# Depthwise matmuls on tiles of 64 rows by 32 columns, and the outputs' variance sums issued together with the next chunks' mean or variance sums

**Profiler page.** One profiled execution on the slowest core, in us unless ns is written; L12 is line 12 of the kernel. 1 busy time (PEld: TensorE's weight loads), 2 busy tenths in 40 slices (PEclk: granted clock), 3 DMA queues, 4 the chain that ended last, 5 costly groups with the idle time before them and its releaser, 6 DMA issues.

```text
span 666.7 us, 10990 instructions
## 1 busy us (share of the span) xinstructions
PE 617.3 (93%) x4084; PEld 328.5 (49%) x4084; DVE 478.6 (72%) x527; ACT 433.1 (65%) x940; POOL 97.8 (15%) x97
## 2 busy tenths in 40 slices
PE   2897899999999989999999999999999999998962
PEld 1632556555555345455556345455556355675210
DVE  2674488687957669649996669549886569398586
ACT  1446385958584956859594866859494876766661
POOL 3000020302030502122020312022020310000040
PEclk9679899999999999999999999999999999999995
DMA  9427886769648686379858565378538455674175
GB/s 200 68 47 156 172 191 159 148 148 190 151 94 174 133 205 163 85 194 209 212 120 203 103 163 165 87 195 214 141 85 212 94 131 159 168 209 110 28 187 145
DMA packets 86428, 100.33 MB, mean 150 GB/s; under 512 B 13604, under 2 KB 63336, under 8 KB 86376
## 3 DMA queue, kind: packets, MB, share of 16 engines
q1 hardware_dynamic: 85680, 99.19, 63.6%
q10 hardware_dynamic: 696, 0.45, 0.3%
HBM read 35.11 MB, written 12.58 MB: 72 GB/s over the span
## 4 chain that ended last, share of the span: by engine, by line
PE 76%; DVE 10%; ACT 5%; issue 3%; DMA 2%; SPq 2%; POOL 0%; ACTq 0%; DVEq 0%; POOLq 0%
PE slot L1129 23%; PE slot L1144 20%; PE stat L1111 7%; PE slot L1158 6%; PE slot L1187 6%; PE gs L1170 5%; PE slot L1123 3%; PE slot L1191 3%; DMA qkT<-in_L_conv_wv_dram 2%; DVE z L831 1%; SPq L361 1%; DVE vt L831 1%; DVE xs L831 1%; ACT Yq L597 1%; PE slot L1064 1%
## 5 line engine op out<-in xcount | busy, mean ns | idle before, releaser
L1144 PE MATMUL slot<-P,wdw 128*64 128x256 f32 x1536 | 178.8, 387 | 3.0 <-issue 3.0
L1129 PE MATMUL slot<-z,wT 64*128 64x512 f32 x768 | 178.9, 604 | 1.1 <-DVE z L823 0.7
L831 DVE SCALAR_TENSOR_TENSOR vt<-Yv,dw_v,vt 128x1024 f32<-128x1024 f32 x120 | 168.6, 1405 | 1.8
L1144 PEld LDWEIGHTS slot<-P,wdw 128*64 128x64 f32 x1536 | 108.6, 138 | 72.8 <-issue 24.2
L666 ACT ACTIVATE acc<-slot 128x1024 f32<-128x1024 f32 x48 | 49.3, 1026 | 102.2 <-PE slot L1144 102.2
L1129 PEld LDWEIGHTS slot<-z,wT 64*128 64x128 f32 x768 | 70.6, 187 | 84.8 <-issue 82.0
L831 DVE SCALAR_TENSOR_TENSOR vs<-Yv,dw_v,vs 128x1024 f32<-128x1024 f32 x56 | 71.6, 1278 | 10.6 <-ACT Yv L626 10.6
L472 POOL TENSOR_TENSOR gsum<-z 128x512 f32<-128x512 f32 x13 | 27.5, 2112 | 308.2 <-ACT z L531 308.2
L637 ACT ACTIVATE acc<-acc 128x256 f32<-128x256 f32 x168 | 68.0, 426 | 0.0
L597 ACT ACTIVATE Yq<-slot,bias 128x512 f32<-128x512 f32 x96 | 60.8, 693 | 0.0
L1158 PEld LDWEIGHTS slot<-ident,acc 128*128 128x128 f32 x384 | 41.9, 141 | 23.2 <-issue 22.1
(11 more groups left out here) (176 smaller groups left out, 661.7 us busy)
## 6 DMA issues: line engine op xcount, KB each, us to landing
P<-Yq SPq DMA_DIRECT2D x384, 132.0 KB, 3.2
z<-in_x_dram SPq DMA_DIRECT2D x30, 384.0 KB, 5.7
xr<-in_x_dram SPq DMA_DIRECT2D x26, 384.0 KB, 7.1
xs<-in_x_dram SPq DMA_DIRECT2D x24, 384.0 KB, 5.7
out_dram<-xr SPq DMA_DIRECT2D x24, 384.0 KB, 5.9
qkT<-in_x_dram SPq DMA_DIRECT2D x4, 384.0 KB, 6.5
out_dram<-qkT SPq DMA_DIRECT2D x4, 384.0 KB, 4.2
xr<-in_x_dram SPq DMA_DIRECT2D x6, 128.0 KB, 11.1
```

The source lines that it names most:

```text
L831: nc.vector.scalar_tensor_tensor(out=o, in0=src, scalar=wcol, in1=o, op0=ALU.mult, op1=ALU.add).then_inc(done if n == ROUNDS else step, 1)
L1129: last = nc.tensor.matmul(dst[:, HN * j:HN * j + HN], wT[half(j), g, 128 * t:128 * t + 128], zb[half(j), g, :], start=(g == 0), stop=(g == ...
L1144: last = nc.tensor.matmul(dst[64 * i:64 * i + 64, PX * p:PX * p + PX], wdw[:, NG * t + g, dd, :], P3[:, t, g, :].rearrange("p (a e) -> p a ...
```

**Timings so far.**

- time, median of 3 runs: 668.9 us (667.9 to 669.7)
- the profiled execution: its own time: 668.4 us
- its span in the profile: 666.7 us
- PE busy: 617.3 us (93%)
- PEld (weight loads) busy: 328.5 us (49%)
- DVE busy: 478.6 us (72%)
- ACT busy: 433.1 us (65%)
- POOL busy: 97.8 us (15%)
- main DMA queue, share of 16 engines: 63.6%
- mean granted TensorE clock: 0.97
- chain that ended last: PE 76%, DVE 10%, ACT 5%, issue 3%, DMA 2%

**Reference program.**

```python
g  = group_norm(x, groups=32, eps=1e-5)                # over 6 channels x 64 x 64
n  = layernorm_over_channels(g, eps=1e-5) * ln1_w + ln1_b
q, k, v = [depthwise3x3(conv1x1(n, w), dw) for w, dw in ((wq, dwq), (wk, dwk), (wv, dwv))]
q, k, v = [t.reshape(4, 8, 24, 4096) for t in (q, k, v)]
q, k = q / norm(q, axis=-1), k / norm(k, axis=-1)
attn = softmax(q @ k^T * scale, axis=-1)               # 24 x 24 per head
o  = (attn @ v).reshape(4, 192, 64, 64)
out = x + layernorm_over_channels(o, eps=1e-5) * ln2_w + ln2_b
```

**Patch.** The depthwise matmul of a group of 16 channels (128 rows by 64 columns) becomes two, each of 8 channels (64 rows by 32 columns), at tile positions (64h, 32k), h 0 or 1 and k 0 to 3; the two halves h write different PSUM banks. The layout of acc, the norms, the scaling matrix `dk` and the output pattern of the transposes follow this. For chunks 0 to 9, `ovar` is no longer a token of its own: in an odd step it goes with `var` (`vo`), in an even step with `mean` (`mo`). Such a token runs 64 x 64 matmuls on the two diagonal quadrants for the chunk's own sum (into `stat`) and on the two off-diagonal ones for the output's sum (into a ring slot, halves swapped); ScalarE then takes that sum from the slot in two halves. The factor of an even output is kept in `gsum` in place of `rstd2`. The work of the last outputs (chunks 10 to 15) is put in another order: `o0@10` comes one step earlier, chunks 14 and 15 are divided over the slots by `last_output`, and squares are taken ahead of copies. VectorE's order of `group_norm`, `center` and `finish` is changed a little.

```diff
     return d + 7 if 4 <= d + 7 < CH else None
 
 
-EVEN = "o0 o1 o2 d0 var d1 T0 d2 T1 c0 ovar T2 c1 c2 mean gram c3"
-ODD = "gm d0 var d1 gv T0 d2 ovar T1 c0 T2 c1 c2 mean gram c3 c4"
-SOFT = "n d0 rk var d1 at T0 d2 o0 T1 o1 c0 T2 o2 c1 mean c2 ovar gram c3"
+EVEN = "o0 o1 o2 d0 var d1 T0 d2 T1 c0 T2 c1 c2 mo gram c3"
+ODD = "gm d0 vo d1 gv T0 d2 T1 c0 T2 c1 c2 mean gram c3 c4"
+SOFT = "n d0 rk var d1 at T0 d2 o0 T1 o1 c0 T2 o2 c1 c2 mo gram c3"
 ORDERS = {
     -3: "mean",
     -2: "var@0 mean@1 c0 c1 c2 var@1 c3",
     -1: "c0 mean c1 c2 var@2 c3 c4",
     0: "d0 d1 T0 d2 T1 c0 T2 c1 c2 mean gram c3",
     CH - 2: "d0 d1 T0 d2 T1 T2",
-    CH - 1: "d0 gram@14 d1 T0 d2 T1 T2 gram",
-    CH: "n o0@10 rk o1@10 at o2@10",
-    CH + 1: "o0@12 ovar@10 o1@12 ovar@11 o2@12 o0@14 ovar@12 o1@14 ovar@13 o2@14 ovar@14 ovar@15",
+    CH - 1: "d0 gram@14 d1 T0 o0@10 d2 T1 T2 gram",
+    CH: "n o1@10 rk o2@10 at ovar@10",
+    CH + 1: "o0@12 ovar@11 o1@12 o2@12 o0@14 ovar@12 o1@14 ovar@13 o2@14 ovar@14 ovar@15",
 }
 
 
 def tokens(d):
+
...
         c = int(at) if at else usual
         if name == "c4" and c % 2 == 0:
             continue
+        if what in ("vo", "mo") and not in_range(d - 4):
+            what = {"vo": "var", "mo": "mean"}[what]
         if in_range(c) and (what not in ("gm", "gv") or gn_at(d)):
             found.append((what, n, c))
     return found
 
 
 STEPS = range(FIRST_STEP, LAST_STEP + 1)
-RING = [t for d in STEPS for t in tokens(d) if t[0] in ("o", "d", "T", "c")]
-STAT = [("gm", 0, 0), ("gv", 0, 0)] + [t for d in STEPS for t in tokens(d) if t[0] in ("var", "mean", "ovar", "gm", "gv")]
+RING = [t for d in STEPS for t in tokens(d) if t[0] in ("o", "d", "T", "c", "vo", "mo")]
+STAT = [("gm", 0, 0), ("gv", 0, 0)] + [t for d in STEPS for t in tokens(d)
+                                       if t[0] in ("var", "mean", "ovar", "gm", "gv", "vo", "mo")]
+
+
+def behind(tok):
+
...
-        wdw = sb("wdw", [128, 24, 2, 64])
+        wdw = sb("wdw", [128, 24, 2, 32])
         ident = sb("ident", [128, 128])
...
-        dk = osq[0:32, 1, 0:384].rearrange("p (u c) -> p u c", u=12)
+        dk = sb("dk", [32, 12, 32])
...
+        def last_square(i, g):
+            return late_sq[:, 1, 0:G3].rearrange("p a (i n) -> p i a n", i=2)[:, i, g]
+
...
         def out_rstd(q):
+            if q < CH - 6:
+                return rstd2[:, :] if q % 2 else gsum
             return {11: rstd[:, :], 12: gsum, 14: rstd[:, :], 15: gsum}.get(q, rstd2[:, :])
...
+            if what == "o" and c == CH - 6 and n == 2:
+                return o_copied, 1
+            if what == "o" and c == LATE_OUT and n == 2:
+                return o_copied, 2
+            if what in ("vo", "mo"):
+                return ln2_step, behind(RING[at]) + 1
...
+
+            def turned_out_factor(tok):
+
+                q, ps = behind(tok), slot_of(tok)
+                act.wait_ge(ovar_done, q + 1)
+                if q > 1:
+                    act.wait_ge(fin_done, q - 1)
+                if q % 2 == 0:
+                    act.wait_ge(mean_done, q + 8)
+                factor = out_rstd(q)
+                for j in range(2):
+                    last = nc.scalar.activation(factor[half(j)], ps[half(1 - j), 0:HN], ACT.Ln, bias=epsc[half(1 - j), 0:1])
+                last.then_inc(ln2_step, 1)
+                act.wait_ge(ln2_step, q + 1)
+                nc.scalar.activation(factor, factor, ACT.Exp, scale=-0.5).then_inc(r2_done, 1)
...
                     act.wait_ge(osum_half, q // 2 + 1)
                 nc.scalar.activation(square_of(q, g), ps[:, :], ACT.Square).then_inc(o_done, 1)
+
+            def last_evacuate(g, ps):
+
+                banks = last_banks(g)
+                for n, (i, gg) in enumerate(banks):
+                    last = nc.scalar.activation(last_square(i, gg), ps[:, HN * n:HN * n + HN], ACT.Square)
+                last.then_inc(o_done, 1)
+                for n, (i, gg) in enumerate(banks):
+                    last = nc.scalar.activation(out_pair(CH - 2)[:, i, gg], ps[:, HN * n:HN * n + HN], ACT.Copy,
+                                                scale=vec[:, gg, 2:3])
+                last.then_inc(o_copied, 1)
...
                         eps = 2 * dd - co + 1
                         for ro in range(2):
-                            m = 32 * co + CG * ro
-                            v = taps[:, :, ro, eps:eps + 1].to_broadcast([128, 24, CG])
-                            i = sel16[:, :].rearrange("p (o c) -> p o c", o=1).to_broadcast([128, 24, CG])
-                            last = nc.vector.tensor_tensor(wdw[:, :, dd, m:m + CG], v, i, ALU.mult)
+                            m = CG * co + C8 * ro
+                            for h in range(2):
+                                v = taps[half(h), :, ro, eps:eps + 1].to_broadcast([64, 24, C8])
+                                i = sel16[half(h), C8 * h:C8 * h + C8].rearrange("p (o c) -> p o c", o=1).to_broadcast([64, 24, C8])
+                                last = nc.vector.tensor_tensor(wdw[half(h), :, dd, m:m + C8], v, i, ALU.mult)
                 last.then_inc(setup_dve, 1)
...
+            def add_last_squares(i):
+
+                dve.wait_ge(o_done, out_n(CH - 2, 1 + i))
+                first = last_square(i, 0)
+                nc.vector.tensor_tensor(first, first, last_square(i, 1), ALU.add).then_inc(sq_half, 1)
+                dve.wait_ge(sq_half, i + 1)
+                nc.vector.tensor_tensor(first, first, last_square(i, 2), ALU.add).then_inc(osum_done, 1)
+
...
                         sum_squares(d + 2)
+                    if gn:
+                        for stage in range(1, 4):
+                            group_norm((d + 3) // 4, stage)
                     if stats_of(d):
                         statistics(stats_of(d))
                     tap_pair(d, 0)
                 if gn_at(d + 1):
                     group_norm((d + 4) // 4, 0)
-                if gn:
-                    group_norm((d + 3) // 4, 1)
                 if not soft:
                     tap_pair(d, 1)
                     if ln:
                         normalise(d + 2)
                 for n in range(1, ROUNDS + 1):
-                    if gn:
-                        if n in (1, 2):
-                            group_norm((d + 3) // 4, n + 1)
-                        if n in (4, 5):
-                            group_norm((d + 3) // 4, n)
+                    if gn and n in (2, 4):
+                        group_norm((d + 3) // 4, 3 + n // 2)
                     if d == CH - 1 and n == ROUNDS:
                         softmax(B - 1, 0)
                     if n > 1 or soft:
                         tap_pair(d, n)
-                if soft and in_range(d + 3):
+                if d % 2 == 0 and in_range(d + 3):
                     center(d + 3)
                 if 0 <= d - 4 < CH - 6:
                     finish(d - 4)
-                if not soft and in_range(d + 3):
+                if d % 2 == 1 and in_range(d + 3):
                     center(d + 3)
-            for stage in range(1, 8):
+            for stage in range(1, 6):
                 softmax(B - 1, stage)
-            for g in (1, 2):
-                add_squares(CH - 6, g)
-            for q in range(CH - 6, CH - 3):
...
-                finish(q)
+            add_squares(CH - 6, 1)
+            for stage in range(6, 8):
+                softmax(B - 1, stage)
+            finish(CH - 6)
+            add_squares(LATE_OUT, 1)
+            scale_output(CH - 5)
+            add_squares(LATE_OUT, 2)
+            add_residual(CH - 5)
+            finish(CH - 4)
             scale_output(CH - 3)
-            add_squares(CH - 2, 2)
+            add_last_squares(0)
             add_residual(CH - 3)
-            dve.wait_ge(ow_last, 1)
+            add_last_squares(1)
             finish(CH - 2)
             finish_by_groups(CH - 1)
 
...
+            def two_sums(tok, src, done):
+
+                q = behind(tok)
+                free, ring = stat_free(tok), slot_free(tok)
+                pe.wait_ge(free[0], free[1])
+                pe.wait_ge(ring[0], ring[1])
+                pe.wait_ge(osum_done, q // 2 + 1)
+                squares, dst = square_of(q - q % 2, 0)[:, HN * (q % 2):HN * (q % 2) + HN], slot_of(tok)
+                for j in range(2):
+                    last = nc.tensor.matmul(stat[half(j), :], mean_bd[half(j), half(j)], src[half(j)], start=True, stop=True,
+                                            tile_position=(64 * j, 64 * j))
+                last.then_inc(done, 1)
+                for j in range(2):
+                    last = nc.tensor.matmul(dst[half(1 - j), 0:HN], mean_bd[half(j), half(j)], squares[half(j)], start=True,
+                                            stop=True, tile_position=(64 * j, 64 * (1 - j)))
+                last.then_inc(ovar_done, 1)
...
                 dst = slot_of(tok)
-                for p in range(4):
+                for r in range(2):
```

(108 more changed lines are left out.)

5 lines of the change are left out of this document (3 added, 2 removed).

**After the run.**

| | before | after |
|---|---|---|
| time, median | 668.6 us | 623.8 us (622.0 to 625.8) |
| span of the profiled execution | 666.7 us | 621.7 us |
| PE busy | 617.3 us (93%) | 542.4 us (87%) |
| DVE busy | 478.6 us (72%) | 487.7 us (78%) |
| ACT busy | 433.1 us (65%) | 436.0 us (70%) |

A forecast was written before the change was run, and what follows sets the result against it. TensorE was taken to bound the middle until another engine is full; 668.9 us less 80 (70 from depthwise tiles, 10 from joint sums), plus 25 of new waits, less 2 in the tail, gave 612 us, range 594 to 635.

The forecast's parts named there:

- the first term: Depthwise tokens in the middle: narrow tiles take 2.2 us for 3.67, 1.45 us less, 48 times, 70 us off TensorE.
- the give-back: New waits as VectorE and ScalarE follow a fixed order over three slots: 1.5 us in each of 16 steps, 25 us.
- the last: Tail: the reordered work there gains 2 us.
- The first holds: Middle of the kernel before: TensorE bounds it, busy for all of the 100 us from 400 to 500 us.
- The second holds in kind: Steps after the change: VectorE busy about 90%, ScalarE 85%, so not all of the 80 us reaches the end.
- a surcharge read from 64 by 64 tiles: Depthwise tokens: four 64x64 tiles run 17% over a perfect quarter, so 2.2 us a token is taken, not 1.84.
- Its rival: Depthwise tokens: narrow tiles don't overlap fully, 60 ns a record, 3.8 us a token; near 675 us; chance of slower 0.04.
- The joint sums, predicted 10 us: Sums over channels on TensorE: joint sums take away about 1.05 us each, ten times, so 10 us.
- This step of the prediction: Tail: the reordered tail was put at 2 us of gain.

The follow-up runs named there:

- run 17: The text given names no such run, and gives no change, time or ratio for it.

**Why the prediction held, and which of its terms were off.**

The prediction was 612 us (594 to 635) and the time is 623.8 us, against 668.6 before. Its four terms were 70 us off TensorE by narrow depthwise tiles, 10 us by joint sums, 25 us given back as new waits, and 2 us gained in the tail. The total came out near by luck in part: the first term was too small, the give-back too small as well and put down to the wrong place, and the last had the wrong sign.

**What bounds the kernel.** The prediction said that TensorE bounds the middle of the kernel before, from the first depthwise token to the last gram products, and that behind the change two other engines would be nearly full, VectorE at 90% and ScalarE at 85%, and make it wait. The first holds. The second holds in kind and is the main thing here, though the two are busy for 83% and 78% of the middle: they don't fill up, their fixed order makes single waits. The narrow tiles and joint sums took 80 us off TensorE's busy time in the middle, and 32 us of that came back as idle time, because part of the pace passed to chains that run through VectorE. With two of the nine taps of VectorE's depthwise work cut to one row of sixteen (some 52 to 56 us less VectorE time), the kernel before stayed at 668.4 us, and the kernel after fell from 623.8 to 596.7 us. With half of the remaining depthwise matmuls left out, the kernel after did not get faster (627.0 us), at a lower granted clock (0.93 in the middle for 0.98). The share of the chain that ended last says the same: PE 76% and DVE 10% before, PE 38% and DVE 33% after.

**The depthwise tokens, predicted 2.2 us for 3.67.** They take 1.96 us, and the depthwise matmuls 98.0 us for 178.8: 80.8 us, not 70. Eight tiles of 64 by 32 share the array nearly as well as two of 128 by 64 did: half of 3.67 us, 1.84, would be perfect. The prediction had added a surcharge read from 64 by 64 tiles (136 ns a record, which is 18 to 19% over a perfect quarter of 115 ns and not 17%); the narrow tiles have 7%. Its rival, that the narrow tiles don't overlap and take 60 ns a record, did not come (the 675 us given for it had no sum behind it): a record takes 31 ns. The Trainium skill, TensorE: Matmul & The Clock Gate, section "Measured speedup vs the span model", tells of the same kind of packing, with speedups of 3.07 for four row tiles and 10.6 for sixteen small ones. The trace here agrees in kind, with 1.87 of a possible 2 over the tiling of before.

**The joint sums, predicted 10 us.** A pair of sums takes 1.02 us, as one did. All sums over channels took TensorE 40.8 us in the middle before and about 31 after; with everything but the narrow tiles in place they took about 29. So the term held for TensorE's work. It did not all reach the end: that last kernel took 656.7 us, 11.9 less than before, but only 6.8 us of it came in the middle, where the joint sums stand.

**The give-back, predicted 25 us by new waits.** It is 32 us of idle time in the middle. The place was wrong: the prediction gave as its reason that ScalarE has to empty a slot every 2 us. TensorE's waits for ScalarE to empty a slot (`acc`, L724, and `Yq`, L639) are 5.7 us in all, and with 37 us less ScalarE work the kernel took 620.1 us, only 3.6 less. The others are of three kinds. First, five waits of 2.2 to 2.4 us, 11.5 us in all, ahead of the joint variance sums of the odd steps. Each ends a chain that begins with the joint mean sum of the step before. The side of VectorE and ScalarE in one, from the timeline of the kernel after (rows between them left out), and last the scaling in another chain:

```profile
281.32 3.91 DVE L895 SCALAR_TENSOR_TENSOR vt<-Yv,dw_v,vt 128x1024 f32<-128x1024 f32 x3
284.73 1.38 ACT L590 ACTIVATE gsum<-slot,epsc 64x512 f32<-64x512 f32 x2
285.16 1.74 DVE L882 TENSOR_TENSOR z<-z,stat 128x1536 f32<-128x1536 f32 x1
286.14 0.63 ACT L593 ACTIVATE gsum<-gsum 128x512 f32<-128x512 f32 x1
286.82 1.75 DVE L942 TENSOR_TENSOR ow<-ow,gsum 128x1536 f32<-128x1536 f32 x1
288.68 2.08 DVE L950 SCALAR_TENSOR_TENSOR xr<-ow,vec,xr 128x512 f32<-128x512 f32 x3
290.67 0.68 DVE L865 TENSOR_TENSOR sq<-sq 128x512 f32<-128x512 f32 x1
291.39 0.69 DVE L867 TENSOR_TENSOR sq<-sq 128x512 f32<-128x512 f32 x1
362.28 1.76 DVE L942 TENSOR_TENSOR ow<-ow,gsum 128x1536 f32<-128x1536 f32 x1 [3.05 <-ACT gsum L593]
```

The joint mean sum is done at 282.3 us. ScalarE, which first finishes squares for the norms of q and k, has turned its output half into the output's factor (`gsum`) at 286.8. VectorE ends its taps, centres the next chunk, scales an older output by this factor, adds the input to it, and only then adds up the squares, until 292.1 us. TensorE has gram products, a 1x1 convolution and one depthwise token to do meanwhile, and is through at 289.9. In three of the five chains VectorE stands idle for the factor, 2.7 to 3.1 us; in the two others, as in this one, it comes to the scaling just as the factor is ready.

From the end of the joint mean sum to the start of the joint variance sum it is 9.8 to 10.3 us in all five. With wide depthwise tiles and the same order it is 9.8 to 10.0 us too, but the depthwise token that TensorE does meanwhile is 1.7 us longer, and the wait only 0.3 to 0.5 us. With VectorE's taps cut it stays at 9.8 to 9.9, and the waits at 10.8 us in all. With less ScalarE work the factor comes sooner: three of the five chains take 8.5 to 9.0 us, and the waits are 7.5 us in all. So these waits come from the length of a chain and not from VectorE's load, and ScalarE is a part of it by its factor, not by the slots that it empties.

Second, two waits of 3.9 and 4.9 us for a sum that GpSimd makes; here is the longer, in the timeline of the kernel after:

```profile
302.12 9.55 POOL L503 TENSOR_TENSOR gsum<-z 128x512 f32<-128x512 f32 x1 [23.00 <-ACT z L558]
...
311.75 2.13 POOL L505 TENSOR_TENSOR gsum<-gsum,z 128x512 f32<-128x512 f32 x1
...
313.93 1.57 PE L1195 MATMUL stat<-gsum,mean_bd 128*128 128x512 f32 x2 [4.88 <-POOL gsum L505]
315.30 4.10 PE L1285 MATMUL gs<-qkT 128*96 128x96 f32 x32
```

The first half of the sum took 9.55 us where its median is 1.8, while VectorE went through its taps without a break. With the taps cut, TensorE's waits for this sum were 0.7 us in all. Third, shorter waits for the softmax chain (5.8 us in the middle) and for the normalised chunk, each 2.3 us or less.

**What the sum left out.** 80.8 us less in the depthwise matmuls and some 10 us less in the sums make 90, but TensorE's busy time in the middle fell by 80.0. Two groups of lines show most of the rest, each before and after, from the groups by line and shape in the middle:

```profile
L1187 PE MATMUL slot<-vt,attn_t 128*64 128x512 f32 x120 | 28.9, 602 | 0.0
L1305 PE MATMUL slot<-vt,attn_t 128*64 128x512 f32 x128 | 31.0, 605 | 0.0
L1170 PE MATMUL gs<-qkT 128*96 128x96 f32 x512 | 46.3, 248 | 1.1 <-ACT qkT L674 1.1
L1285 PE MATMUL gs<-qkT 128*96 128x96 f32 x512 | 49.6, 258 | 1.1 <-ACT qkT L732 1.1
```

The first is work that moved: the first output token of chunk 10 (`o0@10`) now stands in the middle and no longer in the tail, 3 us with the matmuls of `vs` (549.6 to 552.5 us). The gram products took 3.3 us longer. Part of that is the clock behind the new waits: behind the wait of 4.88 us above they take 4.10 us, where they take 2.96 in another step, and the granted clock of 315.3 to 319.3 us is 0.68. Part of it is not, as with the wide tiles, at a clock of 1.00 in the middle, they took 48.3 us in all. Most of what is left of the 10 us is that the records of different lines overlap by 3 to 4 us less.

**The tail, predicted 2 us shorter.** The reordered tail with wide depthwise tiles is 1.7 us shorter, with `o0@10` moved out of it. In the full change the tail is 4.2 us longer than before: at the end of the last gram products (561.0 us) VectorE still has taps to do, and TensorE's matmul for the norms, the first step of the last softmax, waits 5.6 us for it, where it waited 0.8 us before. With the taps cut this wait is gone, and the tail is 53.1 us for 60.7. This step of the prediction failed: the tail does not start afresh here, it inherits the backlog of VectorE.

Together: -80.0 + 31.9 - 1.1 + 4.2 us, where the prediction had -80 + 25 - 2. The first term came out even because two errors of 10 to 11 us cancelled: the tiles were better than predicted, and the rest of TensorE's work in the middle grew. The errors of the last two terms, 7 and 6 us, add up to most of the 12 us by which the time was above the forecast.

**What to carry to other kernels.**

An engine that is busy for 99% of a stretch does not pay out a cut in full, even when the next one is busy for only 75%: here 80 us off TensorE were worth 48 in the middle and 45 in all. Ask for each wait that was nearly zero which chain of other engines runs beside the work that becomes shorter, and how long it is. Reordering and a cut can be worth more together than one by one: narrow tiles alone gave 22.1 us, the sums and orders alone 11.9, both 44.9. And before cutting further, halve the work on trial: here leaving out half of the remaining depthwise matmuls was worth nothing.

**What the runs showed of the hardware.**

- Eight f32 tiles of 64 rows by 32 columns, 256 columns streamed, ran 64 records in 1.96 us, 31 ns each, with 1.48 us of weight loads beside them.
- Four 64 by 64 tiles, two of them on off-diagonal quadrants that read one half of the partitions and write the other, in two PSUM banks, ran as one pack: 1.02 us for both sums, 512 columns each.
- The first of GpSimd's two additions of 128 x 512 f32 for a sum took 1.3 to 9.6 us (median 1.8) in the kernel after, and 1.3 to 3.1 (median 2.2) before. The longest two, 9.55 and 7.92 us, stood beside unbroken VectorE instructions with two tensor inputs; with some of these instructions cut short, the wait for it was 0.7 us in all and not 8.7. By the Trainium skill, GPSIMD Engine Reference, section "1. Specifications", GpSimd shares its SBUF interfaces with VectorE and contends with its instructions of two SBUF inputs; the trace agrees.
- TensorE's granted clock in the stretch right behind its waits differed, and the length of the wait alone does not tell it. In the full change it was 0.50, the level of 1.2 GHz, in the 1.0 us behind a wait of 2.42 us, and the pair of sums took 1.9 us; it was 1.00, the level of 2.4 GHz, in the 1.0 us behind the four other waits of this kind, of 2.22 to 2.41 us, and the pair took 1.0 us. With half of the depthwise records left out it was 0.50 in the 1.9 us behind a wait of 4.78 us, and the pair took 1.9 us.
